# State-space phase of an eight-core kernel: row products and a clamp moved to VectorE, causal masks of three heads summed by TensorE, gates and the first decays set ahead of the sine

## The chip, the cores and the metric

The kernel runs on the 8 cores of one Trainium2 chip, each with one sequence of 512 tokens of width 128. The cores don't talk to each other. The metric is the device time of one execution in microseconds, that of the slowest core. A core has five engines that work beside each other and meet only at semaphores: TensorE (PE, matmuls), VectorE (DVE), ScalarE (ACT, functions by table), GpSimd (POOL) and SyncE (SP, here the issuer of DMAs). In the rows PEclk is the share of full speed (2.4 GHz) that TensorE was granted; 0.50 is its lower level, 1.2 GHz.

## What is computed

Four layers follow each other: attention with relative positions, a mixture of 32 experts, a state-space layer, and two layers of local attention. Only the state-space layer matters here; cut to its core the reference is

```python
z, x, Bp, Cp, dd_dt, dd_A, trap_raw, angles = split(u @ W_in)       # 4 heads of 64, state 64
Bp = _layernorm(Bp, Bn_g, Bn_b); Cp = _layernorm(Cp, Cn_g, Cn_b)
DT = softplus(dd_dt + dt_bias)                                       # (t, head)
phase = cumsum(angles * DT.mean(-1, keepdims=True), axis=1)
Bp_rot = _rope_pairs(Bp, phase); Cp_rot = _rope_pairs(Cp, phase)     # by cos and sin of phase
decay = exp(min(-softplus(dd_A), -A_FLOOR) * DT); trap = sigmoid(trap_raw)
inp = (trap * Bx + (1 - trap) * Bx_prev) * DT                        # Bx = x outer Bp_rot
h_t = decay_t * h_{t-1} + inp_t;   y_t = h_t . Cp_rot_t              # the scan
out = ((y + D * x) * silu(z)) @ W_out
```

## The kernel before

`phase_state_space` computes the scan as a product of masked matrices: for each head h a matrix e[h][s, t] = exp(n_s - n_t) for t > s, where n is the running sum of the decays' logarithms, times the products of B and C (`cb`), times x weighted by its column (`xc`). T = 512 tokens are held as four blocks (`NT`) of P = 128 rows s; of each block's 512 columns only the diagonal block of 128 and what lies to its right (`RIGHT`, 384 + 256 + 128 columns) are kept.

Everything is written out by hand in the order in which each engine runs it; an engine waits at a semaphore until another has counted it up, and what stands behind the waiting instruction waits too. The parts that the change touches, with the lines of the profile:

- **GpSimd** makes small row products over 4 partitions (the heads) and 512 tokens: `w1 = mix*dt` (L1268), `w2` (L1270), `carried` (L1272), `cc` (L1274), then clamps `ez`, the gates' exponential, 128 x 1024 (L1276). Later it makes `xc` (L1280) and `xd` (L1282).
- **TensorE**: `n_row(h)` (L1296) spreads the row n of head h over 128 partitions: a matmul with 4 partitions in, 512 columns out. Two PSUM banks alternate between heads. `keep_warm(n)` (L1300) multiplies ones into a bank that nobody reads, to keep the engine busy. `swap` (L1353) exchanges pairs for the rotation, L1289 turns rows into columns, L1362 and L1367 are the products of B and C, L1373 sums their diagonal (`own`), `heads(0)` and `heads(1)` (L1309 to L1316) are the last products of two heads each, L1383 the projection out.
- **VectorE**: the angle's reduction (L1495 to L1514), `v` (L1516, L1518), `diagonals(h)` (L1461): four operations on 128 columns that take n's column off its row and add the mask `ss.later`, -1e30 at and below the diagonal; the rotation (L1523 to L1528), `prod` (L1533), `pairs(h)` (L1471): e[h] times `cb`, three operations; the gates `zs` (L1538).
- **ScalarE**: `decays(h)`: one exponential of the diagonals (L1392) and three of the right parts out of PSUM (L1394). The sine and cosine (L1430, L1432) need another table than exponential and logarithm, so a table load stands ahead of them and one behind.

In the trace the tiles `keys`, `values` and `key_parts` are rooms of an earlier phase that e, xc, xd, ez and zs use again; `pick_expert` is the room of `dt`, `mix` and others. The semaphores `e_ready`, `cb_ready` and `m_ready` count e[h], the products of B and C, and the finished pairs; `heads(f)` waits for two pairs and, the first time, for `zs` and `xc`.

Of the kernel before, what the change touches and what calls it, by code (L numbers as in the profile page):

```python
# [13 lines left out]
GELU = "gelu_and_others"  # L14
AX_X = mybir.AxisListType.X
# [1148 lines left out]

ROUND = 1.5 * 2.0 ** 23
# [31 lines left out]
def phase_state_space(c):  # L1197
# [5 lines left out]
    with ExitStack() as ctx:  # L1203
# [20 lines left out]
        diag = [ph.sb(f"ss_diag{p}", [P, T]) for p in range(2)]  # L1224
# [8 lines left out]
        cent_ps, var_ps, swap_ps, own_bank, cols_ps, n_ps = bank[7], bank[2], bank[2], bank[2], bank[0], bank[5:7]  # L1233
        own_ps = own_bank[:, 0:NT]
# [6 lines left out]
         decayed, ncs_ready, pool_step, cc_ready, reduced, trigs) = (ph.sem(f"p4_{n}") for n in (  # L1241
            "set_up", "rows", "row_abs", "row_exp", "row_logged", "relued", "dt", "mean_dt", "angled", "ang_copied", "dve_step", "adt",
            "mix_logged", "mixed", "decayed", "ncs", "pool_step", "c", "reduced", "trigs"))
# [5 lines left out]
            "n_cols", "c_cols", "n_cols_copied", "cols_copied", "xc", "n_row", "diag", "e"))  # L1249
        cb_ready, prod_ready, own_cb, own_ready, xd_ready, m_ready, y_ready, yg_ready, o_ready = (ph.sem(f"p4_{n}") for n in (  # L1250
# [8 lines left out]
        with nc.Block() as block:  # L1259
            @block.gpsimd  # L1260
            def _(pool):
                nc.gpsimd.memset(one[:], 1.0).then_inc(set_up, 1)

                nc.gpsimd.memset(ncs[:, T:T + 1], 0.0).then_inc(set_up, 1)
                nc.gpsimd.memset(cc[:, T - 1:T], 0.0).then_inc(set_up, 1)
                pool.wait_ge(mixed, 1)
                pool.wait_ge(dt_ready, 1)
                nc.gpsimd.tensor_tensor(w1[:], mix[:], dt[:], ALU.mult).then_inc(pool_step, 1)  # L1268
                pool.wait_ge(pool_step, 1)
                nc.gpsimd.tensor_tensor(w2[:], dt[:], w1[:], ALU.subtract).then_inc(pool_step, 1)  # L1270
                pool.wait_ge(decayed, 1)
                nc.gpsimd.tensor_tensor(carried[:, 0:T - 1], decay[:, 1:T], w1[:, 0:T - 1], ALU.mult).then_inc(pool_step, 1)  # L1272
                pool.wait_ge(pool_step, 3)
                nc.gpsimd.tensor_tensor(cc[:, 0:T - 1], carried[:, 0:T - 1], w2[:, 1:T], ALU.add).then_inc(cc_ready, 1)  # L1274
                pool.wait_ge(z_exp, 2)
                nc.gpsimd.tensor_scalar(ez[:], ez[:], 1e18, 1.0, ALU.min, ALU.add).then_inc(z_clamped, 1)  # L1276

                pool.wait_ge(x_copied, 2)
                pool.wait_ge(cols_copied, 1)
                nc.gpsimd.tensor_tensor(by_head(xc), by_head(xt[:]), per_head(cols[:, 1]), ALU.mult).then_inc(xc_ready, 1)  # L1280
                pool.wait_ge(own_ready, 1)
                nc.gpsimd.tensor_tensor(by_head(xd), by_head(xt[:]), per_head(own[:]), ALU.mult).then_inc(xd_ready, 1)  # L1282

            @block.tensor
            def _(pe):
# [34 lines left out]
                pe.wait_ge(ss.here, 32)  # L1320
                nc.tensor.matmul(rows_ps, ss.w_rows, xs[:], start=True, stop=True).then_inc(rows, 1)
# [22 lines left out]
                n_row(0)  # L1344
                n_row(1)

                keep_warm(5)
                pe.wait_ge(reduced, 1)
                keep_warm(5)
                pe.wait_ge(reduced, 2)  # L1350
                keep_warm(4)
                pe.wait_ge(v_ready, 1)
                nc.tensor.matmul(swap_ps, ss.swap, v[:], start=True, stop=True).then_inc(swapped, 1)  # L1353
                keep_warm(2)
# [19 lines left out]
                last.then_inc(own_cb, 1)  # L1374
                n_row(3)
# [11 lines left out]
            @block.scalar  # L1387
            def _(act):
                def decays(h):

                    act.wait_ge(diag_ready, h + 1)
                    nc.scalar.activation(e[h][:, 0:T], diag[h % 2][:], ACT.Exp, scale=-1.0)  # L1392
                    for j in RIGHT:
                        last = nc.scalar.activation(e[h][:, RIGHT[j]:RIGHT[j] + WIDE[j]], n_ps[h % 2][:, P * (j + 1):],  # L1394
                                                    ACT.Exp, scale=-1.0, bias=cols[:, 0, j, h:h + 1])
# [36 lines left out]
                nc.scalar.activation(cos[:], rc[:], ACT.Sin).then_inc(trigs, 1)  # L1432
                nc.scalar.preload_act_table_set(LN_EXP)
                decays(0)
                decays(1)
                act.wait_ge(z_clamped, 1)
                nc.scalar.activation(ez[:], ez[:], ACT.Ln).then_inc(z_log, 1)
                act.wait_ge(z_log, 1)
                nc.scalar.activation(ez[:], ez[:], ACT.Exp, scale=-1.0).then_inc(z_sig, 1)
                decays(2)  # L1440
                decays(3)
                c.norm.scalar(act, NORM_SS)

            @block.vector
            def _(dve):
# [8 lines left out]
                def diagonals(h):  # L1454

                    dve.wait_ge(n_ready, h + 1)
                    if h >= 2:
                        dve.wait_ge(e_ready, h - 1)
                    for j in range(NT):
                        at = slice(P * j, P * j + P)  # L1460
                        last = nc.vector.scalar_tensor_tensor(out=diag[h % 2][:, at], in0=n_ps[h % 2][:, at], scalar=cols[:, 0, j, h:h + 1],  # L1461
                                                              in1=ss.later, op0=ALU.subtract, op1=ALU.subtract)
# [56 lines left out]
                dve.wait_ge(n_cols_copied, 1)  # L1519
                diagonals(0)  # L1520
# [10 lines left out]
                diagonals(1)  # L1531
# [3 lines left out]
                pairs(1)  # L1535
# [3 lines left out]
                diagonals(2)  # L1539
# [6 lines left out]
                nc.vector.tensor_tensor(own[:], own[:], ss.d_rep, ALU.add).then_inc(own_ready, 1)  # L1546
                diagonals(3)
                pairs(2)
# [73 lines left out]
class LocalConstants:  # L1622


    def __init__(self, c):
# [4 lines left out]
        self.bf = c.sb("l_bf16_consts", [P, 3 * P], BF16)  # L1630
        self.first_mask, self.mask, self.identb = (self.bf[:, P * k:P * k + P] for k in range(3))
# [550 lines left out]
def lay_out(i):  # L2182
# [112 lines left out]
    d["l_bf16_consts"] = np.concatenate([first_mask, mask, np.eye(P)], axis=1).astype(mybir.dt.np(BF16))  # L2295
# [44 lines left out]
```

## Time and profile before

| | us |
|---|---|
| three runs: median (lowest to highest) | 417.45 (416.36 to 418.09) |
| the profiled execution, device time | 416.94 |
| its span on the slowest core, core 0 | 415.2 |
| spans of the 8 cores | 410.2 to 415.2 |
| state-space phase on core 0, from its first matmul to the sum of the residual | 227.0 to 271.6 |

The profile's page is of core 0. Over the whole span PE is busy 360.6 us (87%), DVE 257.0 (62%), ACT 221.1 (53%), POOL 147.0 (35%). These shares are means over phases with different limits; the phase in question has to be read by itself. A row of the timeline is a start, the busy time of the instructions that are merged in it, and, in brackets, the idle time of the engine ahead of it and what ended it. One fp32 matmul of the program stands as two passes in the trace.

### The profile page before, as it was taken

How to read it: one execution, taken by the hardware profiler on the slowest of the kernel's cores; microseconds unless marked ns; L12 is line 12 of the kernel's file. 1: busy time of each engine (PE TensorE's matmuls, PEld its weight loads, DVE VectorE, ACT ScalarE, POOL GpSimd, SP SyncE). 2: the span in 40 equal slices, each digit the busy share in tenths (PEclk: the TensorE clock that was granted, in tenths of full speed). 3: DMA queues.
4: the chain of work that ended last, by engine and by line, in shares of the span. 5: the costliest groups of instructions: out<-in, count | busy, mean ns of one | idle time of the engine just before them, and what ended most of it. 6: DMA issues, size and time to landing. Idle time of an engine off the chain costs nothing. (4 is left out here: it accounts for less than half of the span.)

```text
span 415.2 us, 5814 instructions; the slowest of 8 cores (410.2 to 415.2 us)
## 1 busy us (share of the span) xinstructions
PE 360.6 (87%) x2060; PEld 172.8 (42%) x2060; DVE 257.0 (62%) x477; ACT 221.1 (53%) x477; POOL 147.0 (35%) x149
## 2 busy tenths in 40 slices
PE   3987798999999997889995999959977897979885
PEld 2653232343342323434442465723455632346641
DVE  0389777786566333768862799647657326757532
ACT  2461144463564764678973465323787342596254
POOL 4028343463200000058972181115755002854210
PEclk9999899999999999999999889778989988987999
DMA  6635980000000001970000000000120000120000
GB/s 181 163 105 154 326 229 2 1 2 0 2 0 2 1 2 30 298 283 2 0 2 2 0 0 0 2 0 2 34 57 2 2 0 0 25 66 2 2 0 25
DMA packets 8125, 20.81 MB, mean 50 GB/s; under 512 B 1392, under 2 KB 4976, under 8 KB 7316
## 3 DMA queue, kind: packets, MB, share of 16 engines
q1 hardware_dynamic: 8096, 20.44, 17.1%
q8 instruction: 16, 0.26, 0.3%
q14 instruction: 13, 0.11, 0.1%
HBM read 16.37 MB, written 2.88 MB: 46 GB/s over the span
## 5 line engine op out<-in xcount | busy, mean ns | idle before, releaser
L749 ACT ACTIVATE probs<-psum 128x512 f32<-128x512 f32 x64 | 37.8, 597 | 42.6 <-PE psum L576 36.8
L839 DVE TENSOR_REDUCE max_wide<-psum 128x1 f32<-128x512 f32 x64 | 41.0, 685 | 15.0 <-PE psum L559 14.6
L990 POOL TENSOR_TENSOR hidden_parts<-hidden_gated,hidden_parts 128x512 f16<-128x512 f32 x28 | 34.3, 1246 | 24.0 <-ACT hidden_parts L1062 24.0
L1997 ACT ACTIVATE l_probs<-psum,l_negmax,l_rq 128x128 f32<-128x128 f32 x64 | 28.5, 457 | 9.3 <-DVE l_negmax L2074 5.8
L467 POOL TENSOR_TENSOR rot<-turned_halves 128x512 f32<-128x512 f32 x16 | 20.4, 1292 | 35.8 <-DVE turned_halves L831 35.8
L1140 DVE TENSOR_TENSOR hidden_gated<-hidden,psum 128x512 f32<-128x512 f32 x32 | 21.2, 682 | 8.0 <-PE psum L1009 3.9
L1730 POOL TENSOR_TENSOR l_probs<-l_probs,l_prob_inverse 128x256 f32<-128x256 f32 x32 | 19.1, 613 | 19.5 <-DVE l_prob_inverse L2079 19.5
L574 PE MATMUL psum<-rot_hi,angle_hi 128*128 128x512 f16 x64 | 24.6, 385 | 0.8 <-ACT probs L749 0.7
L473 POOL TENSOR_TENSOR rot_lo<-rot,rot_hi 128x512 f16<-128x512 f32 x16 | 18.3, 1151 | 19.4 <-ACT rot_hi L742 19.4
L576 PE MATMUL psum<-rot_hi,angle_lo 128*128 128x512 f16 x64 | 24.3, 379 | 0.0
L575 PE MATMUL psum<-rot_lo,angle_hi 128*128 128x512 f16 x64 | 24.3, 379 | 0.0
L549 PE MATMUL psum<-angle_hi,rot_hi 128*128 128x512 f16 x64 | 20.1, 389 | 4.1 <-ACT rot_hi L742 2.9
L1739 POOL TENSOR_TENSOR keys<-l_halves 128x512 f32<-128x512 f32 x8 | 10.2, 1277 | 36.7 <-DVE l_halves L2056 36.6
L1062 ACT ACTIVATE hidden_parts<-hidden_gated 128x512 f16<-128x512 f32 x32 | 19.6, 626 | 6.3 <-DVE hidden_gated L1140 6.1
L1055 ACT ACTIVATE hidden<-psum 128x512 f32<-128x512 f32 x32 | 18.7, 590 | 2.9 <-PE psum L999 2.2
L742 ACT ACTIVATE rot_hi<-rot 128x512 f16<-128x512 f32 x16 | 10.0, 625 | 18.9 <-POOL rot L467 18.8
L984 POOL MEMSET gate_run_on<- 128x128 f32 x1 | 0.2, 205 | 54.2 <-POOLq L150 54.2
L1772 PE MATMUL psum<-l_hx_parts,l_split 128*128 128x512 f16 x48 | 13.8, 441 | 4.8 <-DVE l_hx_parts L2094 4.0
L2053 DVE SCALAR_TENSOR_TENSOR l_halves<-psum,l_weights,l_consts 128x512 f32<-128x512 f32 x16 | 12.0, 748 | 9.1 <-PE psum L1772 8.8
L120 ACT ACTIVATE norm_sq<-psum 128x256 f32<-128x256 f32 x14 | 5.4, 386 | 21.8 <-PE psum L111 20.1
L1843 PE MATMUL psum<-consts,l_probs 128*128 128x128 f32 x64 | 11.9, 314 | 5.9 <-POOL l_probs L1730 5.9
L618 PE MATMUL psum<-probs,v_aug 128*32 128x512 f32 x128 | 16.8, 604 | 0.0
(331 smaller groups left out, 870.7 us busy)
## 6 DMA issues: line engine op xcount, KB each, us to landing
l_weights<-in_l_weights SPq DMA_DIRECT2D x2, 2075.5 KB, 18.8
keys<-in_keys SPq DMA_DIRECT2D x1, 2048.0 KB, 11.2
values<-in_values SPq DMA_DIRECT2D x1, 2048.0 KB, 18.8
values<-values SPq DMA_DIRECT2D x14, 128.0 KB, 2.3
l_consts<-in_l_consts SPq DMA_DIRECT2D x1, 1104.0 KB, 9.3
ss_weights<-in_ss_weights SPq DMA_DIRECT2D x1, 812.0 KB
q_slots<-values SPq DMA_DIRECT2D x6, 128.0 KB, 2.2
k_slots<-values SPq DMA_DIRECT2D x6, 128.0 KB, 2.5
```

The lines of the kernel that those rows point to most:

```text
L467: nc.gpsimd.tensor_tensor(rot[:, r], half[:, r // 2, r % 2, 0], half[:, r // 2, r % 2, 1], ALU.add).then_inc(rot_ready, 1)
L549: nc.tensor.matmul(rough_banks(u, k)[rr], rot_hi[u % 3][:, 2 * pair + rr, q_tile], angle_hi[:], start=True, stop=False)
L574: nc.tensor.matmul(ps, angle_hi[:, keys], rot_hi[t % 3][:, r], start=start, stop=False)
L575: nc.tensor.matmul(ps, angle_hi[:, keys], rot_lo[t % 3][:, r], start=False, stop=False)
L576: return nc.tensor.matmul(ps, angle_lo[:, keys], rot_hi[t % 3][:, r], start=False, stop=not start)
L749: nc.scalar.activation(probs[(4 * t + j) % 3][:, 2 * pair + rr], score_ps[rr], ACT.Exp, scale=SCALE).then_inc(exped, 1)
L839: nc.vector.tensor_reduce(max_wide[:, k, pair, rr, 8:9], rough_banks(u, k)[rr], AX_X, ALU.max).then_inc(maxed, 1)
L990: nc.gpsimd.tensor_tensor(hg_parts[x % (BEHIND + 1)][:, 1], hg[x % BEHIND][:], hg_parts[x % (BEHIND + 1)][:, 0], ALU.subtract).then_inc(po ...
L1062: nc.scalar.activation(hg_parts[x % (BEHIND + 1)][:, 0], hg[x % BEHIND][:], ACT.Copy).then_inc(high_ready, 1)
L1140: nc.vector.tensor_tensor(hg[x % BEHIND][:], h[x % (AHEAD + 2)][:], g_ps[x % 2], ALU.mult).then_inc(gated, 1)
L1730: nc.gpsimd.tensor_tensor(part, part, prec[u % 2][:, 2 * n:2 * n + 2].unsqueeze(2).to_broadcast([P, 2, P]), ALU.mult).then_inc(p_normed, 1)
L1997: last = nc.scalar.activation(probs[u % 2][:, slot], score[u % 2][n][:, P * e:P * e + P], ACT.Exp, bias=negmax[u % 2][:, slot:slot + 1], s ...
```

## The change

GpSimd's five operations go to VectorE, where they stand behind `v`; the clamp becomes two, one for each half of the gates. TensorE sums the mask of heads 0 to 2 in a second bank: `masked_row(h)` multiplies the identity with `not_later` (+1e30 at and below the diagonal, bf16, a fourth block in the local layers' constants) over all 512 columns and adds the row product to it, so ScalarE can take the exponentials of the diagonal blocks straight out of that bank, with n's column as bias, one per block; `diagonals` stays for head 3 alone. One bank (`plain_ps`) holds the rows of all heads now, so a row waits until ScalarE has read the right parts of the one before (`right_read`). `decays(0)` goes ahead of the sine, the gates' logarithm and exponential ahead of `decays(1)`. The warm-ups between are 4, 2 and 4 instead of 14 and 2. The gates' products (`zs`) go ahead of `pairs(1)`, `pairs(2)` ahead of the last `diagonals`.

```diff
-                pool.wait_ge(mixed, 1)
-                pool.wait_ge(dt_ready, 1)
-                nc.gpsimd.tensor_tensor(w1[:], mix[:], dt[:], ALU.mult).then_inc(pool_step, 1)
...
-                nc.gpsimd.tensor_scalar(ez[:], ez[:], 1e18, 1.0, ALU.min, ALU.add).then_inc(z_clamped, 1)
...
                 def n_row(h):
-                    if h >= 2:
-                        pe.wait_ge(e_ready, h - 1)
-                    nc.tensor.matmul(n_ps[h % 2], pick[:, P * h:P * h + P], ncs[:, 0:T], start=True, stop=True).then_inc(n_ready, 1)
+                    if h:
+                        pe.wait_ge(right_read, h)
+                    nc.tensor.matmul(plain_ps, pick[:, P * h:P * h + P], ncs[:, 0:T], start=True, stop=True).then_inc(n_ready, 1)
+
+                def masked_row(h):
+                    if h:
+                        pe.wait_ge(e_ready, h)
+                    nc.tensor.matmul(masked_ps, c.local_consts.identb, c.local_consts.not_later.unsqueeze(1).to_broadcast([P, NT, P]),
+                                     start=True, stop=False)
+                    nc.tensor.matmul(masked_ps, pick[:, P * h:P * h + P], ncs[:, 0:T], start=False, stop=True).then_inc(masked, 1)
...
                 pe.wait_ge(ss.here, 32)
+                pe.wait_ge(c.local_consts.here, 32)
...
                 def decays(h):
-                    act.wait_ge(diag_ready, h + 1)
-                    nc.scalar.activation(e[h][:, 0:T], diag[h % 2][:], ACT.Exp, scale=-1.0)
+                    act.wait_ge(n_ready, h + 1)
                     for j in RIGHT:
...
+                    last.then_inc(right_read, 1)
+                    if h in MASKED:
+                        act.wait_ge(masked, h + 1)
+                        for j in range(NT):
+                            last = nc.scalar.activation(e[h][:, P * j:P * j + P], masked_ps[:, P * j:P * j + P], ACT.Exp, scale=-1.0,
+                                                        bias=cols[:, 0, j, h:h + 1])
+                    else:
+                        act.wait_ge(diag_ready, 1)
+                        last = nc.scalar.activation(e[h][:, 0:T], diag[:], ACT.Exp, scale=-1.0)
                     last.then_inc(e_ready, 1)
...
                 act.wait_ge(n_cols_copied, 1)
+                decays(0)
+                nc.scalar.preload_act_table_set(TRIG)
                 act.wait_ge(reduced, 1)
```

On TensorE, from the variance of B and C to the swap, before (`resid,consts` is a warm-up, `ss_ncs,ss_picks` a row product):

```order
L1342 MATMUL psum<-bc_sq,ss_weights 128x512
L1296 MATMUL psum<-ss_ncs,ss_picks 128x512 x2
L1300 MATMUL psum<-resid,consts 128x256 x14
L1353 MATMUL psum<-bc_v,ss_weights 128x512
L1300 MATMUL psum<-resid,consts 128x256 x2
L1289 MATMUL psum<-consts,ss_c 128x4 x4
```

The same stretch of TensorE now (`l_bf_consts` is the mask product):

```order
L1346 MATMUL psum<-bc_sq,ss_weights 128x512
L1291 MATMUL psum<-ss_ncs,ss_picks 128x512
L1297 MATMUL psum<-l_bf_consts 128x512
L1299 MATMUL psum<-ss_ncs,ss_picks 128x512
L1303 MATMUL psum<-resid,consts 128x256 x4
L1291 MATMUL psum<-ss_ncs,ss_picks 128x512
L1303 MATMUL psum<-resid,consts 128x256 x2
L1355 MATMUL psum<-bc_v,ss_weights 128x512
L1297 MATMUL psum<-l_bf_consts 128x512
L1299 MATMUL psum<-ss_ncs,ss_picks 128x512
L1303 MATMUL psum<-resid,consts 128x256 x4
L1284 MATMUL psum<-consts,ss_c 128x4 x4
```

The 14 warm-ups in a row became four and two with a row between, and mask and row of head 1 with two more warm-ups stand between the swap and the turned rows.

On TensorE, ahead of `heads(0)`, before:

```order
L1367 MATMUL psum<-c_rot,b_rot 128x256
L1296 MATMUL psum<-ss_ncs,ss_picks 128x512
L1373 MATMUL psum<-consts,bc_prod 128x1 x4
L1296 MATMUL psum<-ss_ncs,ss_picks 128x512
L1309 MATMUL psum<-keys,values 64x128
```

And now:

```order
L1370 MATMUL psum<-c_rot,b_rot 128x256
L1291 MATMUL psum<-ss_ncs,ss_picks 128x512
L1376 MATMUL psum<-consts,bc_prod 128x1 x4
L1297 MATMUL psum<-l_bf_consts 128x512
L1299 MATMUL psum<-ss_ncs,ss_picks 128x512
L1291 MATMUL psum<-ss_ncs,ss_picks 128x512
L1312 MATMUL psum<-keys,values 64x128
```

Mask and row of head 2 came in between `own` and the row of head 3.

On VectorE, from `v` to the rotation, before:

```order
L1516 TENSOR_TENSOR bc_v<-psum,bc_rstd 128x512
L1518 TENSOR_SCALAR bc_v<-bc_v,ss_weights 128x512
L1461 SCALAR_TENSOR_TENSOR ss_diag<-psum,ss_cols,ss_weights 128x128 x4
L1523 TENSOR_TENSOR bc_t<-bc_v,ang_cos 128x512
L1525 TENSOR_TENSOR bc_t<-ang_sin,psum 128x512
```

And now:

```order
L1528 TENSOR_TENSOR bc_v<-psum,bc_rstd 128x512
L1530 TENSOR_SCALAR bc_v<-bc_v,ss_weights 128x512
L1532 TENSOR_TENSOR ss_w<-pick_expert 4x512
L1535 TENSOR_SCALAR key_parts<-key_parts 128x512 x2
L1538 TENSOR_TENSOR ss_w<-pick_expert,ss_w 4x512
L1539 TENSOR_TENSOR ss_carried<-ss_decay,ss_w 4x511
L1541 TENSOR_TENSOR ss_c<-ss_carried,ss_w 4x511
L1544 TENSOR_TENSOR bc_t<-bc_v,ang_cos 128x512
L1546 TENSOR_TENSOR bc_t<-ang_sin,psum 128x512
```

The diagonals of head 0 are gone; row products and clamp stand in their place.

## Rows read from the trace of the kernel before

**Rows 1.** Cores: span and mean granted TensorE clock.

```profile
core 0: 415.2 us, clock 0.951
core 1: 410.2 us, clock 0.964
```

**Rows 2.** Timeline of core 0, TensorE: start, busy us, line, passes, idle before.

```profile
239.58 1.98 PE L1296 MATMUL psum<-ss_ncs,ss_picks 4*128 4x512 f32 x4
241.49 8.00 PE L1300 MATMUL psum<-resid,consts 128*128 128x256 f32 x28
249.33 1.02 PE L1353 MATMUL psum<-bc_v,ss_weights 128*128 128x512 f32 x2
...
253.22 1.16 PE L1362 MATMUL psum<-c_rot,b_rot 64*128 64x128 f32 x8
...
255.61 1.12 PE L1296 MATMUL psum<-ss_ncs,ss_picks 4*128 4x512 f32 x2
256.66 1.05 PE L1373 MATMUL psum<-consts,bc_prod 64*128 64x1 f32 x8
...
259.54 0.70 PE L1309 MATMUL psum<-keys,values 128*64 128x128 f32 x4 [0.78 <-DVE key_parts L1538]
...
265.55 0.33 PE L1309 MATMUL psum<-keys,values 128*64 128x128 f32 x1
```

**Rows 3.** Timeline of core 0, VectorE.

```profile
230.22 0.68 DVE L1479 TENSOR_TENSOR pick_expert<-ss_relu_dt,ss_row_log 4x512 f32<-4x512 f32 x1 [0.51 <-ACT ss_row_log L1405]
...
236.59 0.43 DVE L1495 TENSOR_SCALAR ang_turns<-ang_phase 128x512 f32<-128x512 f32 x1
...
238.49 1.64 DVE L1501 SCALAR_TENSOR_TENSOR ang_less<-ang_turns,ang_phase 128x512 f32<-128x512 f32 x1
...
241.92 1.28 DVE L1507 TENSOR_SCALAR ang_r<-ang_less 128x512 f32<-128x512 f32 x1
...
244.47 1.41 DVE L1512 SCALAR_TENSOR_TENSOR ang_rc<-ang_r,ang_turns 128x512 f32<-128x512 f32 x1
...
246.97 1.23 DVE L1518 TENSOR_SCALAR bc_v<-bc_v,ss_weights 128x512 f32<-128x512 f32 x1
248.11 1.11 DVE L1461 SCALAR_TENSOR_TENSOR ss_diag<-psum,ss_cols,ss_weights 128x128 f32<-128x128 f32 x4
...
255.12 3.12 DVE L1471 TENSOR_TENSOR keys<-keys,psum 128x512 f32<-128x512 f32 x6
258.17 1.27 DVE L1538 TENSOR_TENSOR key_parts<-key_parts,psum 128x512 f32<-128x512 f32 x2
...
263.88 1.62 DVE L1471 TENSOR_TENSOR values<-values,psum 128x512 f32<-128x512 f32 x3
```

**Rows 4.** Stretches of core 0: us; busy of PE, PEld, DVE, ACT, POOL; PEclk.

```profile
241.70:245.10 3.40, 3.40 (x9) 2.69 (x9) 3.30 (x5) 1.80 (x2) 3.23 (x3) 0.50 0.00 0
245.10:258.70 13.60, 13.60 (x67) 9.62 (x65) 12.88 (x25) 7.57 (x13) 4.71 (x2) 1.00 0.00 0
258.80:265.60 6.80, 6.06 (x46) 4.83 (x46) 6.20 (x18) 3.34 (x8) 1.90 (x1) 0.50 0.01 2
```

**Rows 5.** Timeline of core 0, GpSimd: its first and last operation in question.

```profile
237.30 2.28 POOL L1268 TENSOR_TENSOR ss_w<-pick_expert 4x512 f32<-4x512 f32 x1 [9.73 <-ACT pick_expert L1412]
...
244.24 3.67 POOL L1276 TENSOR_SCALAR key_parts<-key_parts 128x1024 f32<-128x1024 f32 x1
```

**Rows 6.** Timeline of core 0, ScalarE.

```profile
243.28 1.28 ACT L1430 ACT_TABLE_LOAD   x1 [1.83 <-DVE ang_r L1507]
...
246.37 0.63 ACT L1432 ACTIVATE ang_cos<-ang_rc 128x512 f32<-128x512 f32 x1 [1.06 <-DVE ang_rc L1514]
...
249.79 1.19 ACT L1394 ACTIVATE keys<-psum,ss_cols 128x384 f32<-128x384 f32 x3
...
256.49 1.06 ACT L1439 ACTIVATE key_parts<-key_parts 128x1024 f32<-128x1024 f32 x1
```

**Rows 7.** Timeline of core 0, SyncE's queue: issue of the local layers' constants.

```profile
163.78 0.66 SPq L1636 DMA_DIRECT2D l_bf_consts<-in_l_bf_consts  x1
```

More of the change, by code:

```diff
@@ L14 @@
 GELU = "gelu_and_others"
+TRIG = "trig_and_small"
 AX_X = mybir.AxisListType.X
@@ L1163 @@
 SS_COLS = ROWS + 5 * P + 2 * DI + 3 * P + NT * NH + 4
+MASKED = range(NH - 1)
 ROUND = 1.5 * 2.0 ** 23
@@ L1223, in phase_state_space @@
         cols, own = ph.sb("ss_cols", [P, 3, NT, NH]), ph.sb("ss_own", [P, NT, NH])
-        diag = [ph.sb(f"ss_diag{p}", [P, T]) for p in range(2)]
+        diag = ph.sb("ss_diag", [P, T])
         room_k, room_v, room_p = c.keys[:], c.values[:], c.key_parts[:].rearrange("p k n -> p (k n)").bitcast(F32)
@@ L1249, in phase_state_space @@
             "n_cols", "c_cols", "n_cols_copied", "cols_copied", "xc", "n_row", "diag", "e"))
+        right_read, masked = ph.sem("p4_right_read"), ph.sem("p4_masked")
         cb_ready, prod_ready, own_cb, own_ready, xd_ready, m_ready, y_ready, yg_ready, o_ready = (ph.sem(f"p4_{n}") for n in (
@@ L1344, in _ @@
                 n_row(0)
+                masked_row(0)
+                keep_warm(4)
                 n_row(1)
[L1347 to L1351, printed above, removed]
+                keep_warm(2)
                 pe.wait_ge(v_ready, 1)
                 nc.tensor.matmul(swap_ps, ss.swap, v[:], start=True, stop=True).then_inc(swapped, 1)
-                keep_warm(2)
+                masked_row(1)
+                keep_warm(4)
                 pe.wait_ge(cc_ready, 1)
@@ L1433, in _ @@
                 nc.scalar.preload_act_table_set(LN_EXP)
-                decays(0)
-                decays(1)
-                act.wait_ge(z_clamped, 1)
+                act.wait_ge(z_clamped, 2)
                 nc.scalar.activation(ez[:], ez[:], ACT.Ln).then_inc(z_log, 1)
@@ L1439, in _ @@
                 nc.scalar.activation(ez[:], ez[:], ACT.Exp, scale=-1.0).then_inc(z_sig, 1)
+                decays(1)
                 decays(2)
@@ L1454, in diagonals @@
                 def diagonals(h):
-                    dve.wait_ge(n_ready, h + 1)
-                    if h >= 2:
-                        dve.wait_ge(e_ready, h - 1)
+                    dve.wait_ge(right_read, h + 1)
                     for j in range(NT):
                         at = slice(P * j, P * j + P)
-                        last = nc.vector.scalar_tensor_tensor(out=diag[h % 2][:, at], in0=n_ps[h % 2][:, at], scalar=cols[:, 0, j, h:h + 1],
+                        last = nc.vector.scalar_tensor_tensor(out=diag[:, at], in0=plain_ps[:, at], scalar=cols[:, 0, j, h:h + 1],
                                                               in1=ss.later, op0=ALU.subtract, op1=ALU.subtract)
@@ L1518, in _ @@
                 nc.vector.tensor_scalar(v[:], v[:], ss.gain, ss.shift, ALU.mult, ALU.add).then_inc(v_ready, 1)
-                dve.wait_ge(n_cols_copied, 1)
-                diagonals(0)
+                dve.wait_ge(mixed, 1)
+                one_step = mark(nc.vector.tensor_tensor(w1[:], mix[:], dt[:], ALU.mult))
+                for f in range(2):
+                    dve.wait_ge(z_exp, f + 1)
+                    nc.vector.tensor_scalar(ez[:, f], ez[:, f], 1e18, 1.0, ALU.min, ALU.add).then_inc(z_clamped, 1)
+                dve.wait_ge(decayed, 1)
+                dve.wait_ge(dve_step, one_step)
+                mark(nc.vector.tensor_tensor(w2[:], dt[:], w1[:], ALU.subtract))
+                one_step = mark(nc.vector.tensor_tensor(carried[:, 0:T - 1], decay[:, 1:T], w1[:, 0:T - 1], ALU.mult))
+                dve.wait_ge(dve_step, one_step)
+                nc.vector.tensor_tensor(cc[:, 0:T - 1], carried[:, 0:T - 1], w2[:, 1:T], ALU.add).then_inc(cc_ready, 1)
                 dve.wait_ge(trigs, 1)
@@ L1538, in _ @@
                     nc.vector.tensor_tensor(zs[:, f], ez[:, f], z_ps[f], ALU.mult).then_inc(zs_ready, 1)
-                diagonals(2)
+                pairs(1)
                 dve.wait_ge(own_cb, 1)
@@ L1546, in _ @@
                 nc.vector.tensor_tensor(own[:], own[:], ss.d_rep, ALU.add).then_inc(own_ready, 1)
+                pairs(2)
                 diagonals(3)
-                pairs(2)
                 pairs(3)
@@ L1629, in __init__ @@
         self.ones_pair = self.all[:, 4 * T + P:]
-        self.bf = c.sb("l_bf16_consts", [P, 3 * P], BF16)
-        self.first_mask, self.mask, self.identb = (self.bf[:, P * k:P * k + P] for k in range(3))
+        self.bf = c.sb("l_bf16_consts", [P, 4 * P], BF16)
+        self.first_mask, self.mask, self.identb, self.not_later = (self.bf[:, P * k:P * k + P] for k in range(4))
         self.here = c.sem("l_consts_here")
@@ L2294, in lay_out @@
     first_mask = np.where((col < LD) & (np.arange(P)[:, None] < LD), NEG, mask)
-    d["l_bf16_consts"] = np.concatenate([first_mask, mask, np.eye(P)], axis=1).astype(mybir.dt.np(BF16))
+    d["l_bf16_consts"] = np.concatenate([first_mask, mask, np.eye(P), -later], axis=1).astype(mybir.dt.np(BF16))
     ones_blk = np.kron(np.eye(2, dtype=np.float32), np.ones((LD, LD), np.float32))
```

17 lines of the change are left out of this document (5 added, 12 removed).

## Prediction

> **What bounds the kernel now.** I read the cores first: the metric is the slowest core, core 0 with 415.2 us at a mean granted clock of 0.951, while core 1 needs 410.2 us at 0.964 [rows 1]. The change lies in the state-space phase, 227 to 271.6 us on core 0, so I then read that phase engine by engine. TensorE is never long idle in it. What the reader should look for is the one gap of 0.78 us at 259.54, ahead of the products of heads 0 and 1 (`heads(0)`): it ends with VectorE's second gate product (`zs`), whose pair ends at 259.44 [rows 2, 3]. From there TensorE runs through: `heads(0)` holds it until 265.55, and `heads(1)` starts then, just when VectorE has ended `pairs(3)` at 265.50 [rows 2, 3]. So the end of the phase has two conditions that come together: TensorE's own queue, and the last `pairs`. Third come the clock windows: the granted clock is 0.50 from 241.7 to 245.1 and again from 258.8 to 265.6, that is, under `heads(0)` [rows 4]. Fourth is the cause of VectorE's long chain: from 237.30 to 247.91 GpSimd works on row products and the clamp of `ez` [rows 5], and in that time VectorE's plain steps take 1.64, 1.28, 1.41 and 1.23 us where the same kinds take 0.68 (row L1479) and 0.43 (row L1495) without GpSimd beside them [rows 3].
>
> **VectorE, with GpSimd quiet.** Two angle steps like L1501 save 2 x (1.64 - 0.68) = 1.9, two like L1507 save 2 x (1.28 - 0.43) = 1.7, L1512 saves 1.41 - 0.68 = 0.7, and L1518 saves 1.23 - 0.43 = 0.8: 5.1 us. `v` is then ready at 248.2 - 5.1 = 243.1. The moved work is added behind it: four row products of 0.68 and two clamps of 0.43, 3.6 us, so `cc` is ready at 246.7. `diagonals(0)`, 1.11 us, is gone from this place [rows 3]. GpSimd keeps only the two wide products, so nothing of it delays VectorE here.
>
> **ScalarE.** Before, ScalarE waited 1.83 us for the reduced angle ahead of the table load at 243.28, so it is free from 241.45 [rows 6]; now `decays(0)` fills that. Three right-hand exponentials take 1.19; the four masked ones of 128 columns are not in this trace. The 128-wide member inside the group of three is no longer than a third of it, 0.40, and a single pass over 512 columns is 0.63 in the cosine's row, so four cost 0.63 to 1.6 us; I take 1.1, nearer to the group's short members. Head 0 is done at 243.8, the table load (1.28) at 245.1, sine and cosine (0.63 each, rounded up) at 246.4: only 0.6 us ahead of the 247.00 of before [rows 6]. The second load ends at 247.7, `Ln` and `Exp` of the gates (1.06 each) at 249.9, where `Exp` ended at 257.55 before. `decays(1)` ends at 252.2. ScalarE is nowhere last.
>
> **TensorE's queue** decides what of this arrives. The unit prices: a row product of 512 columns costs 0.99 (1.98 for two). The 14 warm-ups of 256 columns are 28 passes in 8.0 us, 3.6 us of it at half clock: (1.8 + 4.4) / 28 = 0.22 a pass, 0.44 a warm-up at full clock and twice that at half [rows 2, 4]. The mask product of 512 bf16 columns has no row in this trace; it costs at least nothing and at most a whole fp32 product of the same columns, 0.99. It is one operation of bf16 where the row lists two for each fp32 product, so I take 0.3, under half, and keep 0 to 0.99 for the range. From 239.58: row 0 0.97, mask and row for head 0 1.25, so 241.8. Here the clock is 0.50 as before, and four warm-ups take 3.4: 245.2. Row 1 takes 1.0, two warm-ups 0.9, so `swap` starts at 247.1 (249.33 before): 2.2 us gained. But from `swap` to the first product of B and C (L1362) TensorE needed 253.22 - 249.33 = 3.89 us, all of it its own queue; that stretch now also holds mask and row of head 1, 1.3, and two warm-ups more, 0.9. So it lasts 6.1, and L1362 comes at 253.2, as before. VectorE has `crot` ready by about 250.2, so three of its five microseconds end as waiting for TensorE. Behind L1362: 2.39 to the third row product (255.61 - 253.22), 1.05 for it, 1.05 for `own`, then, new, 1.3 for mask and row of head 2, and 1.0 for row 3: 260.0. The clock was down from 258.8 before [rows 4]; if it is so again, row 3 takes up to 1.0 more: 261.0. I take 260.4, since the fall may come a little later with the work.
>
> **What opens `heads(0)`.** On VectorE `pairs(0)` starts with the first product of B and C at 254.2 and ends at 256.0; the gates no longer wait for ScalarE, so `zs` takes 1.3, to 257.3; `pairs(1)`, now behind it, 1.6 more: 258.9. This is 0.5 us ahead of 259.44, but TensorE is not there. The gap of 0.78 is filled by 1.3 us of mask work, and `heads(0)` starts 0.9 us late. It still lies under half clock until 265.6; the 0.9 us that hang over run at full clock, so they cost half: it ends at 266.0 instead of 265.55.
>
> **The last `pairs`.** Head 2's mask is summed at 258.8, its exponentials end at 259.9, `pairs(2)` (1.6) at 261.5. Row 3 at 260.4 lets ScalarE end the right parts at 261.6; after `pairs(2)` the one `diagonals` that is left (1.11) ends at 262.8, its exponential (0.63) at 263.5, `pairs(3)` (1.62) at 265.2. That is ahead of 266.0, so TensorE alone sets `heads(1)`, 0.45 us late, and behind it nothing is changed. In total three diagonals (3 x 1.11) leave VectorE, which had to spare from then on, and three masks, each with a second product of its row (3 x 1.3), enter TensorE, which had not; that six of 21 warm-ups leave it (2.6 us) about pays for two of the three.
>
> **At nothing.** TensorE's new wait for the local constants at the phase's start: their load is issued at 163.78, 63 us ahead of the phase [rows 7], and the 32 KB that the mask adds to it hide in that time too. `xc` on GpSimd still starts with the copied columns beside `prod`, as before, and `prod` has until 256.6, when `own` comes up.
>
> **Sum.** The profiled execution took 416.94 us, 1.7 more than its span, and the median of the runs is 417.45. 416.94 + 0.45 = 417.4 against the profiled execution, 417.9 against the median; I give 417.7. With a mask product at 0 and masked exponentials at 0.63, TensorE gains 3 x 0.3 = 0.9 and `heads(0)` starts as before: 416.9. With 0.99 for each mask product it is 3 x 0.7 = 2.1 later, half of it under the raised clock: 418.8.
>
> **Rivals.** (a) *The clock stays up.* TensorE has no gap in front of `heads(0)` any more. For it: on the faster cores the mean clock is higher, 0.964 on core 1, and that core is 5 us shorter [rows 1]. Against it: the fall at 241.7 came while TensorE had no gap either; it had run row products over 4 partitions and little else [rows 2, 4], and now more such rows stand ahead of `heads(0)`. If the fall under `heads(0)` is gone, row 3 ends at 260.0, `heads(0)` (6.0 at half clock) at 263.0, but `pairs(3)` not before 265.0, so `heads(1)` gains only 0.5. If the fall at 241.7 is gone too, on each of the slow cores, 3.4 us at half clock give 1.7 more: 417.45 - 2.2 = 415.3.
>
> The page "TensorE: Matmul & The Clock Gate" of the Trainium skill (Part 1, What's actually happening) has the gate follow how busy TensorE has lately been, which by the missing gap would favour this rival; the fall at 241.7 in a stretch without a gap [rows 2, 4] speaks against reading it as busy time alone.
>
> (b) *Slower: the clock stays down.* Before, the fall at 241.7 met a solid run of 14 warm-ups, 241.49 to 249.33, and the clock rose at 245.1 inside it [rows 2, 4]. Now four warm-ups stand there, and behind them row products of four partitions alternate with two to four warm-ups up to L1362. If the clock is still at half when row 1 runs, a further stretch like that of 241.7 to 245.1 costs 1.7 us of queue, and all of it reaches `heads(0)`, since TensorE is the late one: 417.7 + 1.7 = 419.4 for one stretch, 421.1 for two. It decides from the point at which the four warm-ups end before the clock rises. On core 0 they end at 245.2 against 245.1, a close call; I put 420.
>
> (c) *It does not do what it says*: VectorE's steps stay slow because something else than GpSimd slows them. Then `v` is ready at 248.2, `cc` at 251.8, and with four more steps of 0.68 `crot` at 254.5, so L1362 comes 1.3 us late: 419.0. Against it speaks L1495, 0.43 just before GpSimd starts, beside 1.28 for the same kind under GpSimd [rows 3, 5].
>
> **How the numbers follow.** Forecast 0.66, between 416.7 and 418.9; (a) 0.14; (b) 0.16; (c) 0.04. About half of (a), and little of the rest, ends over 0.5% (2.1 us) faster, which is also about what a measurement of this kernel can tell from no change: 0.11. Most of (b) is over 0.5% slower: 0.14. The rest, 0.75, is within. The range leaves out the far half of (a) and of (b): 415.2 to 419.8.
>
> **What would show it.** Right: angle steps of 0.7 and 0.43 us on VectorE, `swap` about 2 us earlier, L1362's counterpart within 0.6 us of its old place in the phase, no gap ahead of `heads(0)`, its start 0.3 to 1.2 us later and the clock at 0.50 under it. Wrong: the B and C products over 1 us earlier, a clock of 1.00 under `heads(0)` on the slow cores, or one of 0.50 between row 1 and L1362's counterpart.

## The result, and the profile after

The changed kernel is slower, by 1%. Its median is 422.9 us (419.1 to 424.5) against 418.0 (416.4 to 419.8) of the kernel before on the same chip; the ratio is 1.0099, with a 95% interval from 1.0071 to 1.0128. In 7 of its 14 runs one half of the chip was slowed; such runs (here up to 450.4 us) are left out of every time and ratio in this document. The forecast was 417.7, between 415.2 and 419.8. The profiled execution of the changed kernel took 421.1 us. Its cores (span, mean granted clock), to be set beside [rows 1]:

```profile
core 0: 412.5 us, clock 0.960
core 1: 410.8 us, clock 0.968
core 2: 419.0 us, clock 0.948
core 3: 415.7 us, clock 0.951
core 4: 411.0 us, clock 0.964
core 5: 419.3 us, clock 0.948
core 6: 412.4 us, clock 0.959
core 7: 410.6 us, clock 0.968
```

Five cores lie among the cores of before (410.2 to 415.2), and core 3 is 0.5 us above them by something that comes after this phase; two stand out, both at 0.948, and the metric takes the slower of them. From here on "+x" is the time in a core's state-space phase, from its first matmul, and the phase's end is the start of its last residual sum. On six cores the changed phase ends at +42.4 to +42.6 (before: +42.15 on cores 1 and 5, +43.25 to +44.45 on the others); on cores 2 and 5 at +48.7 and +49.0.

What core 5 did shows in its stretches (us; busy of PE, PEld, DVE, ACT, POOL; PEclk), which answer to [rows 4]:

```profile
232.60:242.80 10.20, 9.90 (x31) 4.74 (x30) 8.42 (x15) 5.67 (x11) 0.00 (x0) 1.00 0.00 0
242.80:253.00 10.20, 10.20 (x18) 5.02 (x17) 5.76 (x11) 9.42 (x17) 0.00 (x0) 0.50 0.00 0
253.10:263.20 10.10, 10.10 (x51) 6.49 (x49) 6.14 (x11) 2.17 (x7) 2.33 (x1) 1.00 0.00 0
263.30:270.10 6.80, 6.80 (x21) 3.06 (x21) 4.13 (x12) 2.93 (x9) 1.90 (x1) 0.50 0.01 2
```

The clock fell at +14.3, as it had before on four cores (there at +14.3 to +15.0), but it stayed at 0.50 for 10.2 us instead of 3.4. (A fifth core of before, core 2, fell at +12.6, and its clock came back after 6.8.) TensorE was busy in all of that time: 18 passes in 10.2 us, and 51, smaller ones among them, in the next 10.1. Which passes they were is told by TensorE's timeline on core 5, beside [rows 2]:

```profile
242.16 0.39 PE L1297 MATMUL psum<-l_bf_consts 128*128 128x512 bf16 x1
242.47 1.78 PE L1299 MATMUL psum<-ss_ncs,ss_picks 4*128 4x512 f32 x2
244.19 3.78 PE L1303 MATMUL psum<-resid,consts 128*128 128x256 f32 x8
247.90 2.07 PE L1291 MATMUL psum<-ss_ncs,ss_picks 4*128 4x512 f32 x2
249.90 2.08 PE L1303 MATMUL psum<-resid,consts 128*128 128x256 f32 x4
251.77 1.66 PE L1355 MATMUL psum<-bc_v,ss_weights 128*128 128x512 f32 x2
...
258.63 1.16 PE L1365 MATMUL psum<-c_rot,b_rot 64*128 64x128 f32 x8
```

Four warm-ups, a row over 4 partitions at 2.0 us, two warm-ups: each at about twice its price. Only under the swap, at +24.5, does the clock come back. The products of B and C (L1365) start at +30.1, where undisturbed cores have +23.8.

An undisturbed core, core 0, on TensorE and then on VectorE:

```profile
244.94 1.02 PE L1355 MATMUL psum<-bc_v,ss_weights 128*128 128x512 f32 x2
245.80 0.38 PE L1297 MATMUL psum<-l_bf_consts 128*128 128x512 bf16 x1
246.11 1.12 PE L1299 MATMUL psum<-ss_ncs,ss_picks 4*128 4x512 f32 x2
...
251.16 1.16 PE L1365 MATMUL psum<-c_rot,b_rot 64*128 64x128 f32 x8
...
255.90 1.82 PE L1299 MATMUL psum<-ss_ncs,ss_picks 4*128 4x512 f32 x2
257.53 1.91 PE L1291 MATMUL psum<-ss_ncs,ss_picks 4*128 4x512 f32 x2
259.36 0.70 PE L1312 MATMUL psum<-keys,values 128*64 128x128 f32 x4
```

```profile
237.48 0.69 DVE L1513 SCALAR_TENSOR_TENSOR ang_less<-ang_turns,ang_phase 128x512 f32<-128x512 f32 x1
...
239.02 0.42 DVE L1519 TENSOR_SCALAR ang_r<-ang_less 128x512 f32<-128x512 f32 x1
...
247.42 0.69 DVE L1549 TENSOR_TENSOR c_rot<-bc_t 64x512 f32<-64x512 f32 x1
249.78 0.19 DVE L1551 COPY ss_cols<-psum 128x32 f32<-128x32 f32 x1 [1.67 <-PE psum L1284]
...
252.42 1.82 DVE L1483 TENSOR_TENSOR keys<-keys,psum 128x512 f32<-128x512 f32 x3 [1.74 <-PE psum L1365]
```

VectorE's steps fell to 0.69 and 0.42, as [rows 3] had let expect. But it now waits twice for TensorE, 1.67 and 1.74 us, and `heads(0)` (L1312) has no gap ahead of it any more: it comes at +32.0, later than the +30.55 of an undisturbed core before, with the last two rows at half clock (1.82 and 1.91 us for 1.12). "Undisturbed" means here that the clock was up from the phase's start until the stretch around `heads(0)`, where it fell on every core of both kernels.

### The profile page after: what moved, and what is told of

Its sections match the earlier page's. It is cut to its first block and busy times, and to the rows that moved or that the text cites. A ratio compares the mean times of both kernels' runs of the same rounds, so it can differ in the third digit from the quotient of the medians.

```text
span 419.3 us, 5802 instructions; the slowest of 8 cores (410.6 to 419.3 us)
## 1 busy us (share of the span) xinstructions
PE 363.8 (87%) x2057; PEld 171.0 (41%) x2057; DVE 251.7 (60%) x471; ACT 222.5 (53%) x486; POOL 137.0 (33%) x144
## 5 line engine op out<-in xcount | busy, mean ns | idle before, releaser
L991 POOL TENSOR_TENSOR hidden_parts<-hidden_gated,hidden_parts 128x512 f16<-128x512 f32 x28 | 34.3, 1246 | 24.5 <-ACT hidden_parts L1063 24.5
L1758 POOL TENSOR_TENSOR keys<-l_halves 128x512 f32<-128x512 f32 x8 | 10.2, 1278 | 32.8 <-DVE l_halves L2075 32.7
L1791 PE MATMUL psum<-l_hx_parts,l_split 128*128 128x512 f16 x48 | 12.9, 418 | 5.2 <-DVE l_hx_parts L2113 4.0
```

Source lines behind the costliest of these rows:

```text
L991: nc.gpsimd.tensor_tensor(hg_parts[x % (BEHIND + 1)][:, 1], hg[x % BEHIND][:], hg_parts[x % (BEHIND + 1)][:, 0], ALU.subtract).then_inc(po ...
L1791: last = nc.tensor.matmul(to, of[:, int(n == 1)], by[:, int(n == 2)], start=(n == 0), stop=(n == 2))
```

## The experiments

The theory after the result: the long low stretch on a few cores is what the metric sees, and it comes from the row products over 4 partitions, which keep TensorE busy and still don't hold its clock. Its rivals: the cut warm-ups alone did it, or the masks' place in TensorE's queue costs as much on all cores.

**e1, rows over 128 partitions.** The tile of the running sum and the pick matrices get 124 partitions of zeros; passes and order stay.

```diff
-        self.picks = c.sb("ss_picks", [NH, (NH + 1) * P])
+        self.picks = c.sb("ss_picks", [P, (NH + 1) * P])
-        ncs = ph.sb("ss_ncs", [NH, T + 1])
+        ncs = ph.sb("ss_ncs", [P, T + 1])
-                nc.gpsimd.memset(ncs[:, T:T + 1], 0.0).then_inc(set_up, 1)
+                nc.gpsimd.memset(ncs[:], 0.0).then_inc(set_up, 1)
```

> The changed kernel with every row product (n_row and the second half of masked_row) read over 128 partitions instead of 4: the running sum's tile and the pick matrices are padded with zeros, nothing else moves and the passes are as many and as long. Theory 1 (the granted clock stays at 0.50 for 10.2 us from about 14.5 us into the phase because the row products over 4 partitions don't hold it up, as rival b has it): no low stretch of 10 us is left, on the two slow cores of the changed kernel's profile the residual sum comes near +42.5 us after the phase's first matmul instead of +48.7 and +49.0, and the time is 412 to 417 us. Theory 2 (the long low stretch comes from too few warm-ups or from TensorE's waits, whatever the rows' partitions): some cores still show 10 us at 0.50 and the time stays at 421 to 424 us.

Measured: 416.7 us (415.9 before on this chip), ratio to before 1.0014 (0.999 to 1.0038). No core of the profile has a low stretch between +5 and +35; the phase ends at +39.9 to +41.5 on all eight. A core that had begun the phase at half clock, core 2, in the stretch where the changed kernel's cores 2 and 5 stayed low:

```profile
229.90:260.00 30.10, 28.73 (x146) 17.89 (x144) 24.24 (x48) 20.06 (x42) 4.23 (x2) 1.00 0.00 1
```

The padding takes nothing from TensorE's passes and gives back nearly all of the loss, so theory 1 holds: with 4 partitions in, a busy TensorE is let down. The profiles of all runs say it more sharply. In the four kernels with narrow rows (before, changed, e3, e4) 11 cores were at half clock for 3.4 us from between +0.4 and +1.4 on, and all 11 fell again at +14.1 to +14.9. In the nine with wide rows 28 cores began in that way, and no core fell between +5 and +17 (later falls, in e8 and e11, come behind waits of TensorE). So the narrow rows decide whether cores fall there, and which of them do goes with the clock at the phase's start.

What the padding doesn't do is win against before. In part that is the metric: the slowest core of this profile, core 4, is late by its entry into the phase (231.3 us; the others 224.9 to 228.7), not by the phase. And its timeline on core 5 shows where the next wait sits:

```profile
257.03 1.09 PE L1319 MATMUL psum<-consts,values 128*64 128x128 f32 x16
260.26 0.32 PE L1312 MATMUL psum<-keys,values 128*64 128x128 f32 x1 [2.13 <-DVE values L1483]
```

With `heads(0)` at full clock TensorE is done early and stands 2.13 us for `pairs(3)`.

**e2, the same padding in the kernel before.**

> The kernel before with the row products over 128 partitions, the same padding alone. Theory 1: the low stretch that began at 14.3 to 14.7 us into the phase (3.4 us, on four of eight cores) goes away, worth up to 1.7 us on those cores, while heads(0) still lies partly under 0.50, since the sums of own over one column stand ahead of it: 415.5 to 418 us. Theory 2: as before, 418 us.

Measured: 420.3 us (415.9 before), ratio 1.0087 (1.0056 to 1.0118): slower, a miss of both theories. The low stretch at +14 is gone on all cores, as theory 1 has it, but on six of eight a new one stands at +37 to +41 (on core 0 from 265.54):

```profile
231.50:265.50 34.00, 29.41 (x152) 18.83 (x150) 31.76 (x57) 18.53 (x33) 14.17 (x7) 1.00 0.00 0
265.60:268.90 3.30, 3.30 (x21) 2.17 (x22) 0.39 (x1) 0.00 (x0) 0.00 (x0) 0.50 0.00 0
```

```profile
262.70 1.09 PE L1316 MATMUL psum<-consts,values 128*64 128x128 f32 x16 [0.85 <-POOL values L1282]
265.45 0.43 PE L1309 MATMUL psum<-keys,values 128*64 128x128 f32 x1 [1.65 <-DVE values L1471]
```

`heads(0)` now runs at full clock and gains nothing by it: TensorE waits 0.85 us for `xd` and 1.65 for `pairs(3)`, the clock falls just behind these waits, and `heads(1)`, which nothing covers, runs at half. The phase ends at +44.5 to +45.1 on these cores. Before, the half clock had lain under `heads(0)`, where VectorE's `pairs` hid it: core 6 here, at full clock to +49, ends at +42.16, and an undisturbed core of before, with the half clock under `heads(0)`, at +42.15.

**e3, twelve warm-ups instead of four** behind mask and row of head 0.

```diff
                 masked_row(0)
-                keep_warm(4)
+                keep_warm(12)
                 n_row(1)
```

> The changed kernel with keep_warm(12) instead of keep_warm(4) between mask and row of head 0 and the row of head 1; everything else as changed. Theory 1 and the theory that the cut warm-ups alone did it: the low stretch from about 14.5 us is 3.4 us long at most instead of 10.2, but eight warm-ups of 0.43 us, 3.5 us, enter TensorE's queue on every core, since it is the late engine; the slow cores come to about +46 to +47 instead of +49, the undisturbed ones from +42.5 to +46; the time is 419 to 422 us. If TensorE is not the late engine in this stretch, the undisturbed cores stay at +42.5 and the time falls to 414 to 417.

Measured: 421.5 us, ratio 1.0146 (1.0095 to 1.0197). Four of eight cores still fall at +14.1 to +14.7; one comes back after 3.4 us, three after 6.8, none stays for 10.2. So a denser run of warm-ups shortens the stretch but not on every core to 3.4, and the expectation of 3.4 us at most was wrong. On undisturbed cores the phase ends at +45.9 instead of +42.5: eight warm-ups, 3.45 us, reach the end in full, so TensorE's queue is the late one there.

**e4, one part alone: the row products and the clamp on VectorE**, all else as before.

```diff
-                nc.gpsimd.tensor_tensor(w1[:], mix[:], dt[:], ALU.mult).then_inc(pool_step, 1)
...
+                one_step = mark(nc.vector.tensor_tensor(w1[:], mix[:], dt[:], ALU.mult))
...
                 dve.wait_ge(n_cols_copied, 1)
                 diagonals(0)
```

> The kernel before with one part of the change alone: GpSimd's four row products and the clamp on VectorE behind v; diagonals of all heads on VectorE, 14 and 2 warm-ups, order on ScalarE as before. Theory 1 (TensorE's queue holds the phase): VectorE has v 5 us earlier, but 14 warm-ups still stand ahead of the swap, so the swap moves by 0 to 1 us and the time stays within 1 us of before, 417 to 419 us. Theory 2 (this part is the gain and the masks are the loss): the swap comes 2 us or more earlier and the time is 415 us or less.

Measured: 417.3 us (415.9 before), ratio 1.001 (0.9973 to 1.0048): no change. On core 0 the swap comes at +19.3 (+19.9 undisturbed before), the phase ends at +41.1 (+42.15); where the clock falls at +14.7, on core 5, it ends at +44.1 as before. `v` is ready 4.4 us ahead of the swap and waits behind 14 warm-ups:

```profile
238.94 6.31 PE L1288 MATMUL psum<-resid,consts 128*128 128x256 f32 x28
245.09 1.02 PE L1341 MATMUL psum<-bc_v,ss_weights 128*128 128x512 f32 x2
```

**e5, the kernel of e1 without the warm-ups between row 1 and the swap and behind mask and row of head 1.**

```diff
                 n_row(1)
-                keep_warm(2)
...
                 masked_row(1)
-                keep_warm(4)
```

> The changed kernel with row products over 128 partitions, as in e1, and without the two warm-ups between the row of head 1 and the swap and the four between mask and row of head 1 and the turned rows: 2.6 us less in TensorE's queue ahead of the products of B and C. Theory 1 (TensorE's queue holds this stretch, and with wide rows the warm-ups aren't needed for the clock): the products of B and C come 1.0 to 2 us earlier than in e1 (there 22.35 us into the phase on undisturbed cores), until VectorE's rotation, ready at about 21 us, is the late one; no low stretch in the phase's middle; the time is 413.5 to 416.5 us. Theory 2 (each warm-up holds the clock): a low stretch of 3.4 us or more before the products of B and C, and the time at 417 us or above.

Measured: 416.9 us (417.3 before on this chip), ratio 0.9958 (0.9904 to 1.0012): not told from no change. B and C come at +20.8, 1.6 us ahead of e1, the phase ends at +38.3 on three cores, at +39.6 on one, and at +41.1 to +41.3 on four. No low stretch stands in the middle, so with wide rows these warm-ups aren't needed. The four late cores are late through a low stretch at +34 to +38, which begins behind the wait for `pairs(3)`; on core 1:

```profile
265.66 0.32 PE L1312 MATMUL psum<-keys,values 128*64 128x128 f32 x1 [2.13 <-DVE values L1481]
...
266.25 0.75 PE L1314 MATMUL psum<-keys,values 128*64 128x384 f32 x1
```

The product ahead of it, of the same form, took 0.49 us; the clock fell at 266.35.

**e6, mask and row of head 2 and row 3 ahead of `own`**, on top of e5 (the three calls change places).

> As e5, and mask and row of head 2 and the row of head 3 stand ahead of the sums of own on TensorE. In e1 undisturbed cores waited 2.4 us between heads(0) and heads(1), for pairs(3), which hangs on these two rows. If that chain is the phase's end, heads(1) comes 0.5 to 1 us earlier than in e5 and the time is 0.5 to 1 us less; if xd, which hangs on own, then becomes late, it is as e5 or later.

Measured: 416.5 us, ratio 0.996 (0.9901 to 1.0019), as e5. The phase ends at +38.6 where e5 has +38.3: the expected 0.5 to 1 us didn't come.

**e7, a dose: the mask product three times** for each head, on the kernel of e1.

```diff
+                    nc.tensor.matmul(masked_ps, c.local_consts.identb, ..., start=False, stop=False)
+                    nc.tensor.matmul(masked_ps, c.local_consts.identb, ..., start=False, stop=False)
```

> The kernel of e1 with the identity times not_later summed three times instead of once for each of the three heads (the mask is 3e30 then; e is the same), so 2 x 0.22 to 0.3 us more of TensorE for each head and nothing more on other engines: a dose for TensorE's queue. If the queue is what the products of B and C wait for, they come 0.9 to 1.2 us later on undisturbed cores (22.35 us into the phase in e1, so 23.3 to 23.5), the swap 0.45 to 0.6 (two heads' masks stand ahead of the first, one ahead of the second). If VectorE is, they don't move by over 0.2.

Measured in one execution (421.3 us): on core 1, which is undisturbed to +35, the swap at +16.96 (e1: +16.52), B and C at +23.22 (+22.35), `heads(0)` at +30.11 (+28.81): 0.44, 0.87 and 1.30 us for one, two and three doses. A mask product is 0.22 us here:

```profile
242.83 0.38 PE L1297 MATMUL psum<-l_bf_consts 128*128 128x512 bf16 x1
243.04 0.38 PE L1299 MATMUL psum<-l_bf_consts 128*128 128x512 bf16 x1
...
254.04 1.16 PE L1369 MATMUL psum<-c_rot,b_rot 64*128 64x128 f32 x8
```

Every dose arrives whole: with wide rows and the clock up, the changed phase hangs on TensorE's queue from the first row to `heads(0)`, and on nothing else.

**e8, the masks undone**: rows and clamp on VectorE, wide rows, six warm-ups, diagonals of all heads on VectorE.

> The kernel before with the row products over 128 partitions, GpSimd's row products and clamp on VectorE, and six warm-ups ahead of the swap instead of 14; no masks on TensorE, diagonals of all heads on VectorE, ScalarE's order as before. Theory 1 (masks on TensorE cost its queue more than they give): the residual sum of undisturbed cores comes at +39.5 to +41 us into the phase (e4: 41.12, e1: 39.87), and the time is 414 to 417.5 us, no worse than e1. If the masks are the gain of the change, this one is worse than e1 by 1 us or more in the undisturbed phase: +41 or later.

Measured: 415.6 us beside 417.3 of before, ratio 0.9974 (0.9923 to 1.0025), so the time can't be told from that of before, nor from e1's ratio. On core 1, whose clock is at half only under `heads(0)`, the phase ends at +40.4, half a microsecond behind e1's best cores; there TensorE still waits 1.12 us for `pairs(3)`, so VectorE is last and the half clock does not make the difference. On such a core the masks' removal is no gain. Six of eight cores stay at half clock for 10.2 us from +24 on, with wide rows, and end at +42.2 to +42.8; on core 0:

```profile
245.00:252.20 7.20, 4.88 (x29) 3.47 (x28) 7.09 (x18) 2.99 (x5) 0.88 (x1) 1.00 0.00 0
252.30:262.40 10.10, 10.10 (x28) 5.01 (x29) 8.80 (x22) 6.08 (x12) 2.82 (x2) 0.50 0.01 2
```

Here TensorE was idle for a third of the time ahead of the fall. In the low stretch it then ran the products over 64 partitions and the sums of `own` with one column. So narrow rows are one way into a long low stretch, and not the only one.

**e9, five warm-ups between `heads(0)` and `heads(1)`**, on top of e5, and **e10, e5 again** on the same chip.

```diff
                 heads(0)
+                pe.wait_ge(e_ready, 3)
+                for _ in range(5):
+                    nc.tensor.matmul(masked_ps[:, 0:H], c.ones, xs[:, 0:H], start=True, stop=True)
                 heads(1)
```

> As e5, with five warm-ups between heads(0) and heads(1), into the bank of the masks, which is free by then. In e5 five of eight cores showed 0.50 for 3.4 us from about 34 us into the phase, where TensorE, done with heads(0), waits some 2 us for pairs(3); those cores came to +41.3 instead of +39.6 and +38.3. If the idle wait is what lets the clock fall there, this low stretch is gone, the cores come to +38.3 to +39.7, and the time is 0.5 to 1.5 us under e5's. If warm-ups delay heads(1), the undisturbed cores come later than +38.3.

> The kernel of e5 once more, beside e9 on the same chip, since e5's interval reached from 0.990 to 1.001: a ratio of 0.993 to 0.998 to before, and 0.5 to 1.5 us over e9.

Measured: e9 414.6 us (416.8 before), ratio to before 0.9945 (0.9915 to 0.9976); e10 416.9, ratio 1.0007 (0.9983 to 1.0031). In e5's profile the low stretch at +34 stood on four cores (the expectation counts five), in e10's on five, which end at +41.3. In e9's it is gone on all eight cores, and the phase ends at +38.4 on four and +39.8 on four. The warm-ups fill the wait to the end, on core 1:

```profile
262.88 2.43 PE L1384 MATMUL psum<-resid,consts 128*128 128x256 f32 x10
265.24 0.32 PE L1312 MATMUL psum<-keys,values 128*64 128x128 f32 x1
```

They cost 0.15 us on cores that would not have fallen. This is the version that beats both kernels: 0.55% under before, with the changed kernel 0.99% over it. Of the 96 core spans behind e9's ratio none reaches 417 us; of the changed kernel's 56, 13 do; of the 184 of the kernel before in e9's batch, 2.

**e11, ScalarE's part undone**: `decays(0)` behind the sine again, on the kernel of e1 (the call moves behind the second table load).

> The kernel of e1 with one part of the change undone: decays(0) behind the sine and the second table load, as before (the gates stay ahead of decays(1)). The sine comes 2.4 us earlier, head 0's exponentials 3.9 us later. If ScalarE's order matters on TensorE's queue, the row of head 1, which waits for the right parts of head 0, comes late and the swap with it, by 2.5 us or more, and the products of B and C come after +24 on undisturbed cores instead of +22.35. If it doesn't, they stay within 0.3.

Measured in one execution: 423.4 us; the swap at +21.4, B and C at +27.2 on core 0, 3.5 us behind e1's cores that also began the phase at half clock (+17.85 and +23.7):

```profile
243.00 1.89 PE L1303 MATMUL psum<-resid,consts 128*128 128x256 f32 x8
248.15 1.12 PE L1291 MATMUL psum<-ss_ncs,ss_picks 128*128 128x512 f32 x2 [3.26 <-ACT keys L1397]
```

The row of head 1 waits for head 0's right parts, since all rows share one bank now. So `decays(0)` ahead of the sine is not a gain by itself; it is the condition of the one bank.

## Why the prediction was wrong

- **VectorE, with GpSimd quiet: right.** The steps take 0.69 and 0.42. e4 shows that this part alone moves the swap by 0.6 us and an undisturbed core's end by 1.0, and the time by nothing that can be told.
- **ScalarE: right in its sum.** The four masked exponentials take 1.17 us (1.1 estimated). That the order there carries weight, as e11 shows, the prediction had not said: "ScalarE is nowhere last" holds only as the change sets it.
- **TensorE's queue on an undisturbed core: right up to the products of B and C, mis-sized behind them.** B and C come at +23.8 (+23.9 before), mask and row take 0.31 and 1.05. But `heads(0)` starts 1.4 to 1.6 us late, where 0.9 was forecast and 0.3 to 1.2 allowed: the clock falls at +28.8 already, under mask row 2 and row 3, and not at 258.8 (+31.8), which was the place on core 0, a core that had fallen at +14. That the phase still ends only 0.3 us later (0.45 forecast) is in part luck: `heads(0)` then runs more of its work at full clock, and from its start to the end the phase takes 10.4 us instead of 11.6. The forecast's sum is the sum of a core whose clock does not stay down.
- **The step that failed** is "Here the clock is 0.50 as before, and four warm-ups take 3.4: 245.2. Row 1 takes 1.0". It lets the clock return where it had returned with 14 warm-ups in a row. On cores 2 and 5 it did not: row 1 took 2.0, two warm-ups and most of the swap were at half, and 10.2 us at 0.50 stand for 3.4. That is the prediction's own last sign of being wrong. e1 shows the narrow rows as the cause of the fall, and e3 that the cut warm-ups lengthened it: with 12 in a row it lasted 3.4 to 6.8 us. The case was written down as rival (b), with its place, its mechanism and a "close call" on core 0, and given 0.16.
- **Rival (b)'s price was near.** Two further stretches were put at 421.1; there were two, and the profiled execution took 421.1. The exact match is luck: the median is 422.9, and the terms differ. Against the cores of before that had also fallen (+44.1), the phase ends 4.6 to 4.9 us later. Up to the products of B and C it is 3.9 (+30.1 against +26.2), for which 6.8 us more at half clock account with 3.4, by half of that time; up to `heads(0)` come another 1.9 to 2.2, the masks and their rows; from there to the end 1.2 are won back, as on an undisturbed core.
- **What was weighed wrongly** is the chance on eight cores. Only two of eight went that way in the profile, but the slowest core is the time. If each core goes that way, independently, with a chance of one or two in eight, at least one of eight does so 66% or 90% of the time (1 - 0.875^8, 1 - 0.75^8); the text reckoned core 0 alone. In the runs the share was about that: 13 of 56 core spans reach 417 us, and the slowest core does in each of the 7 runs (an estimate, since a span does not show why it is long).
- **Rival (a)** did not come, and e1 shows its worth: with the clock held, the phase ends 1.0 to 2.6 us ahead of the changed kernel's undisturbed cores (+39.9 to +41.5 against +42.5), yet the time only equals before, where the rival had 415.3. **Rival (c)** fell by the first VectorE rows.
- In e2 the gain that went missing could be followed: a higher clock under `heads(0)` was given back as idle time, and the idle time as a low clock under `heads(1)`.

Not settled: how often a core enters the phase at half clock in the way that leads to the fall at +14 (two cores in the changed kernel's profile, four in that of before); this is decided ahead of the phase, and one profile of each doesn't tell a share. Open, too, is why core 2 of before fell at +12.6 without having entered so, and why of four cores with 12 warm-ups one came back after 3.4 us and three after 6.8. Not run is the kernel before with its warm-ups cut and nothing else; that they set the length of the stretch rests on e3 beside the changed kernel.

## What to carry to other kernels

Where TensorE's clock moves, a busy share near 100% is no cover: look at the granted clock by stretch, on every core, and at what the passes were. Before cutting filler, ask whether the stretch still holds solid work in which a fallen clock can return, and price the case for the slowest of all cores. A filler costs in full where TensorE's queue is the late one and next to nothing in a wait; widen narrow operands and fill the waits together: padding alone moved the half clock to a place that nothing covers and made the kernel before slower (e2), and with the last wait filled the same padding was part of a gain (e9).

## What the runs showed of the hardware

- Row products with 4 partitions in kept TensorE busy and were followed by a fallen clock on 11 of 11 cores that had entered the phase at half clock from +0.4 to +1.4 on; with zeros in the other 124 partitions none of 28 such cores fell, at the same 1.0 us for a row.
- A fallen clock came back after 3.4 us on five cores where 14 warm-ups stood in a row (before, e4) and after 6.8 on one (core 2 of before); after 3.4 or 6.8 with 12 (e3); after 10.2 with four and two between narrow rows.
- GpSimd and VectorE changed places at `prod`: before, GpSimd's wide product started 0.9 us ahead and took 1.90 us, VectorE's product 1.52; now VectorE starts 0.1 us ahead and takes 0.68, GpSimd 2.33. The Trainium skill's page "SBUF — State Buffer" (Who interferes with whom) calls the port pair that the two share an exclusive lock, which the first to issue keeps for its whole instruction. The rows agree in which of the two waits.
